# Second attention on 64x64 tiles: maxima first, Newton roots, straight code, sums as accumulator outputs

## The diff under test

Scores, projected values and the sums of squares of the queries go in tiles of 64 rows and 64 columns, without block-diagonal copies; even and odd heads have a bank of scores each. The subtraction and the scaling are taken into the exponent: an activation for every head, with the inverse norm as scale and the negative scaled maximum (made by GpSimd) as bias, read straight from the scores' bank, and its sum over the keys is its accumulator output. So a block's scores wait for the exponents of the block before. The inverse norms of the queries come from an integer guess and three Newton steps on GpSimd, for a chunk at once. Squares, gains and scaling of the keys, and the normalization of the output rows, go from VectorE to GpSimd; one of the two products of the rotation stays in its bank. All five engines follow an order of four equal phases a chunk, one for each block, in which the transposes lag by one block and the output by two. In the lattice TensorE's product of a step stands in front of the spread of a later one. The loops of the lattice, the second attention and the experts are written out.

```diff
-        bd_store = [prod_bd[:, 0:4 * CT], lat_w[:].rearrange("p a d -> p (a d)")]
-        k_bd = [m[:, 0:2 * CT].rearrange("p (b h s) -> p b h s", b=CB, h=2) for m in bd_store]
-        v_bd = [m[:, 2 * CT:4 * CT].rearrange("p (b h s) -> p b h s", b=CB, h=2) for m in bd_store]
+        kT2 = [prod_bd[:, n * CT:(n + 1) * CT] for n in range(2)]
+        vT2 = [prod_bd[:, n * CT:(n + 1) * CT] for n in (2, 3)]
...
+        q_neg = sb("q_neg", [P, CHUNK_BLOCKS * HEADS])
+        q_rms2 = [q_rms[:], x_tok[:, 2]]
+        q_neg2 = [q_neg[:], x_tok[:, 3]]
+        q_root_y, q_root_t = x_tok[:, 0], x_tok[:, 1]
...
@@ GpSimd @@
-            with pool.Fori(0, CHUNKS // 2 - 2) as i:
-                order.enter(i, P_LAT)
+            for i in range(0, CHUNKS // 2 - 2):
                 lattice_step(i * 2 + 3, 1, True, True, True)
                 lattice_step(i * 2 + 4, 0, True, True, True)
-            order.leave(CHUNKS // 2 - 2)
             lattice_step(CHUNKS - 1, 1, True, False, True)
...
-            def q_root(c, j, first):
-
+            def q_root(c, par):
+
+                pool.wait_ge(q_rms_in, c + 1)
+                for step in range(NEWTON_STEPS):
+                    order(pool.tensor_tensor(q_root_t, q_root_y, q_root_y, ALU.mult))
+                    order.wait()
+                    order(pool.tensor_tensor(q_root_t, q_root_t, q_var[:], ALU.mult))
+                    order.wait()
+                    order(pool.tensor_scalar(q_root_t, q_root_t, -0.5, 1.5, ALU.mult, ALU.add))
+                    order.wait()
+                    to = q_rms2[par] if step == NEWTON_STEPS - 1 else q_root_y
+                    order(pool.tensor_tensor(to, q_root_y, q_root_t, ALU.mult))
+                    order.wait()
+                pool.tensor_scalar(q_neg2[par], q_rms2[par], -1.0, None, ALU.mult).then_inc(q_rms_out, 1)
+
+            def exp_bias(c, par, j):
                 if j == 0:
-                    pool.wait_ge(q_rms_in, c + 1)
-                if not first:
-                    pool.wait_ge(att2_dr_ready, c * CHUNK_BLOCKS + (j - CHUNK_BLOCKS + 1))
-                at = slice(j * HEADS, (j + 1) * HEADS)
-                pool.tensor_tensor(q_rms[:, at], q_var[:, at], half_neg[:, 0:HEADS],
-                                   ALU.pow).then_inc(q_rms_out, 1)
-
-            def scale(c, j):
-
-                pool.wait_ge(q_rms_out, c * CHUNK_BLOCKS + (j + 1))
-                pool.wait_ge(att2_d_ready, c * CHUNK_BLOCKS + (j + 1))
-                pool.tensor_tensor(heads(j), heads(j), over_keys(q_rms[:, j * HEADS:(j + 1) * HEADS]),
-                                   ALU.mult).then_inc(att2_dr_ready, 1)
+                    pool.wait_ge(q_rms_out, c + 1)
+                for h in range(2):
+                    pool.wait_ge(att2_m_ready, (c * CHUNK_BLOCKS + j) * 2 + h + 1)
+                    pool.tensor_tensor(heads_of(p_neg[:, j % 2], h), heads_of(p_max[:, j % 2], h),
+                                       heads_of(q_neg2[par][:, j * HEADS:(j + 1) * HEADS], h),
+                                       ALU.mult).then_inc(att2_b_ready, 1)
 
...
+            def phase(b, j):
+                exp_bias(b, b % 2, j)
+                if j == 0 and b > 1:
+                    out_norm(b - 2)
+                if j == 2 and b + 1 < CHUNKS:
+                    key_finish(b + 1)
+                if j == 3 and b + 1 < CHUNKS:
+                    q_root(b + 1, (b + 1) % 2)
+                if b > 0 or j >= 1:
+                    softmax_divide(*lag(b, j, 1))
+                if j == 0 and b + 1 < CHUNKS:
+                    key_square(b + 1)
+                if j == 2 and b > 0:
+                    out_rows(b - 1)
+
...
@@ TensorE @@
+                    if i > 0 or back:
+                        before, n = (c, i - 1) if i > 0 else (c - 1, DOUBLES - 1)
+                        pe.wait_ge(z_ready, dve_z(before, n))
+                        if on_pool(n):
+                            pe.wait_ge(zp_ready, pool_z(before, n))
+                        lattice(par if i > 0 else 1 - par, n)
                     if i + 2 < DOUBLES or front:
                         pe.wait_ge(z_ready, dve_z(c, i))
                         if on_pool(i):
@@ -1163,13 +1204,6 @@
                             if i + 2 == DOUBLES:
                                 pe.wait_ge(wT_ready, c + 2)
                             spread(1 - par, i + 2 - DOUBLES)
-                    if i > 0 or back:
-                        before, n = (c, i - 1) if i > 0 else (c - 1, DOUBLES - 1)
-                        if not front and i + 2 >= DOUBLES:
-                            pe.wait_ge(z_ready, dve_z(before, n))
-                        if on_pool(n):
-                            pe.wait_ge(zp_ready, pool_z(before, n))
-                        lattice(par if i > 0 else 1 - par, n)
...
             def scores(c, par, j, first=False):
                 n = c * CHUNK_BLOCKS + j
                 if j == 0:
-                    pe.wait_ge(kbd_ready, c * 2 + 2)
+                    pe.wait_ge(kT_ready, c + 1)
                     pe.wait_ge(q_sum_ready, (c + 1) * PAIRS)
                 if not first:
-                    pe.wait_ge(att2_d_ready, n)
+                    pe.wait_ge(att2_e_ready, n)
+                pe.sem_inc(pe_gate, 1)
                 for half in range(2):
-                    mm(bank[4 + half][:], ident_bf[:], mask_bf[:], start=True, stop=False,
-                       skip_group_check=True)
+                    for h in range(2):
+                        at = slice(h * SEQ, (h + 1) * SEQ)
+                        mm(score_heads[h][half * SEQ:(half + 1) * SEQ, :], ident_bf[at, at], mask_bf[at, :],
+                           start=True, stop=False, skip_group_check=True)
                 for p in range(PAIRS):
-                    for b2 in range(2):
-                        toks = (2 * j + b2) * SEQ
-                        ins = mm(bank[4 + p // 4][b2 * SEQ:(b2 + 1) * SEQ, (p % 4) * P:(p % 4 + 1) * P],
-                                 qr[par][p][:, toks:toks + SEQ], flat(k_bd[par][:, 2 * j + b2]),
-                                 start=False, stop=(p % 4 == 3), skip_group_check=True)
+                    for half in range(2):
+                        for h in range(2):
+                            at = slice(h * D, (h + 1) * D)
+                            toks = slice((2 * j + half) * SEQ, (2 * j + half + 1) * SEQ)
+                            ins = mm(score_heads[h][half * SEQ:(half + 1) * SEQ, p * SEQ:(p + 1) * SEQ],
+                                     qr[par][p][at, toks], kT2[par][at, toks],
+                                     start=False, stop=(p == PAIRS - 1), skip_group_check=True)
                 ins.then_inc(att2_s_done, 1)
 
+            def value_proj(c, par, j, free=True):
+
+                if j == 0:
+                    pe.wait_ge(vT_ready, c + 1)
+                if free:
+                    pe.wait_ge(pT_ready, (c * CHUNK_BLOCKS + (j - 1)) * 2)
+                pe.sem_inc(pe_gate, 1)
+                for h in range(2):
+                    for r in range(2):
+                        at = slice(r * D, (r + 1) * D)
+                        ins = mm(values_ps[r][h * SEQ:(h + 1) * SEQ, :],
+                                 vT2[par][at, (2 * j + r) * SEQ:(2 * j + r + 1) * SEQ],
+                                 wo_w[at, h].rearrange("p a d -> p (a d)"), start=True, stop=True)
+                ins.then_inc(vw_done, 1)
+
...
-            def q_norms(c, p):
-                if p == 0:
-                    pe.wait_ge(vbd_ready, c * 2 + 2)
+            def q_norms(c, p, first=False):
                 pe.wait_ge(q_sq_ready, c * PAIRS + (p + 1))
-                ins = norms(p)
+                if p == 5 and not first:
+                    after(pe, o_read, c - 1)
+                if p == 0 and not first:
+                    pe.wait_ge(q_rms_in, c)
+                for j in range(CHUNK_BLOCKS):
+                    at = norm_at + j * HEADS + 2 * p
+                    for half in range(2):
+                        toks = j * P + half * SEQ
+                        ins = mm(bank[0][half * SEQ:(half + 1) * SEQ, at:at + 2], q_sq[:, p % 2, toks:toks + SEQ],
+                                 head_of[:], start=(p == 0 and j == 0), stop=True, skip_group_check=True)
...
+            def phase(b, j, par, prev, front, more):
                 f = b + 1
+                scores(b, par, j, not prev and j == 0)
+                if j < 3 and front:
+                    queries(f, 1 - par, 2 * j + 2)
+                if j == 3 and more:
+                    queries(f + 1, par, 0)
+                value_proj(b, par, j, prev or j >= 2)
+                if j == 2 and more:
                     chunk_T(f + 1)
+                if j == 3 and front:
+                    keys_T(f, more)
+                if j < 3 and front:
+                    q_norms(f, 2 * j + 1)
+                    q_norms(f, 2 * j + 2)
+                if prev or j >= 2:
```

(230 more changed lines are left out.)

419 lines of the change are left out of this document (120 added, 299 removed).

## The program it belongs to

```python
q = x @ wq.T                                  # 16 heads of 64
kv = x @ wkv.T
k, v = (kv[..., :N_KV * D_HEAD], kv[..., N_KV * D_HEAD:])
...
q = _rmsnorm(_rope(q), q_norm_w)
k = _rmsnorm(_rope(k), k_norm_w)
...
scores = jnp.einsum('bqgtd,bqgsd->bqgts', q, k) * scale
scores = jnp.where(mask[None, None, None], scores, NEG)
attn = jax.nn.softmax(scores, axis=-1)
out = jnp.einsum('bqgts,bqgsd->bqgtd', attn, v)
...
return out @ wo.T
```

## The kernel as it stood

| | before |
|---|---|
| time, median of 3 (lowest, highest) | 2293.44 us (2290.63, 2295.67) |
| profiled execution: its own time, span of the trace | 2290.73 us, 2288.6 us |
| TensorE matmul, weight load | 2171.9 us (95%), 1650.6 us (72%) |
| VectorE | 1585.6 us (69%) |
| ScalarE | 1144.9 us (50%) |
| GpSimd | 552.9 us (24%) |
| mean granted TensorE clock | 0.979 |

### Its profile

One profiled execution on the slowest core, in us unless ns is written; L12 is line 12 of the kernel. 1 busy time (PEld: TensorE's weight loads), 2 busy tenths in 40 slices (PEclk: granted clock), 3 DMA queues, 4 the chain that ended last, 5 costly groups with the idle time before them and its releaser, 6 DMA issues.

```text
span 2288.6 us, 42684 instructions
## 1 busy us (share of the span) xinstructions
PE 2171.9 (95%) x15312; PEld 1650.6 (72%) x15344; DVE 1585.6 (69%) x2673; ACT 1144.9 (50%) x2231; POOL 552.9 (24%) x616
## 2 busy tenths in 40 slices
PE   6999999999999999999999999998998998999697
PEld 4777777777777777777777777765556676776465
DVE  4666666666666666666666667756666798998566
ACT  2555555555555555555555555545663343444365
POOL 3100000100100100010010011016774565666433
PEclk9999999999999999999999999999997999999799
DMA  3000000000000000000000000000000000000000
GB/s 96 3 3 2 4 2 3 4 2 3 4 2 3 3 2 3 3 2 3 2 4 3 2 4 2 1 1 1 2 0 1 1 2 2 1 2 1 1 8 13
DMA packets 58009, 11.56 MB, mean 5 GB/s; under 512 B 55136, under 2 KB 56864, under 8 KB 57632
## 3 DMA queue, kind: packets, MB, share of 16 engines
q1 hardware_dynamic: 57887, 9.89, 2.5%
HBM read 8.83 MB, written 1.05 MB: 4 GB/s over the span
## 4 chain that ended last, share of the span: by engine, by line
PE 68%; issue 12%; DVE 9%; POOL 7%; ACT 3%; SPq 0%; POOLq 0%; DVEq 0%; DMA 0%; ACTq 0%
PE bank L936 21%; PE bank L929 14%; PE bank L931 14%; PE bank L921 6%; PE bank L913 2%; PE bank L1130 1%; DVE rope_s L2323 1%; DVE p_max L2267 1%; DVE zT L2320 1%; DVE p_sum L2284 1%; DVE p_sc L2274 1%; POOL p_sc L735 1%; POOL q_rms L785 1%; PE bank L1285 1%; POOL q_sq L735 1%
## 5 line engine op out<-in xcount | busy, mean ns | idle before, releaser
L1962 DVE SCALAR_TENSOR_TENSOR prod_bd<-bank,neg_b,abar 128x450 f32<-128x450 f32 x684 | 468.3, 685 | 441.1 <-PE bank L936 429.0
L1491 ACT ACTIVATE ah_sb<-bank 128x450 f32<-128x450 f32 x684 | 373.3, 546 | 632.7 <-PE bank L931 632.4
L936 PE MATMUL bank<-ah_sb,w_s 128*128 128x450 f32 x1368 | 628.4, 540 | 0.0
L929 PEld LDWEIGHTS bank<-mix,h_sb 128*128 128x128 f32 x2736 | 466.1, 189 | 192.8 <-issue 178.3
L929 PE MATMUL bank<-mix,h_sb 128*128 128x150 f32 x2736 | 581.3, 294 | 0.7 <-ACT h_sb L1487 0.7
L931 PE MATMUL bank<-mix,h_sb 97*128 97x150 f32 x2736 | 574.7, 291 | 0.0
L1487 ACT ACTIVATE h_sb<-bank 128x512 f32<-128x512 f32 (+1 forms) x684 | 406.3, 595 | 65.2 <-PE bank L921 38.7
L931 PEld LDWEIGHTS bank<-mix,h_sb 97*128 97x128 f32 x2736 | 436.5, 190 | 0.0
L921 PE MATMUL bank<-w_hl,y_hl 128*128 128x512 f32 (+1 forms) x684 | 423.5, 620 | 7.2 <-DVE y_hl L1954 7.2
L1971 DVE TENSOR_REDUCE sT<-prod_bd 128x900 f32 (+1 forms) x342 | 372.6, 1089 | 40.5 <-DVE prod_bd L1962 16.2
L583 POOL COPY pT<-p_sc 75x144 f32<-75x144 f32 x172 | 51.8, 329 | 1032.3 <-PE bank L913 1026.3
(11 more groups left out here) (348 smaller groups left out, 2676.3 us busy)
## 6 DMA issues: line engine op xcount, KB each, us to landing
p_sc<-in_x_dram SPq DMA_DIRECT2D x42, 56.2 KB, 2.0
p_sc<-in_x_dram SPq DMA_DIRECT2D x44, 28.1 KB, 2.3
lat_w<-in_lat_w_dram SPq DMA_DIRECT2D x1, 1024.0 KB, 4.9
vw<-in_q_w_dram SPq DMA_DIRECT2D x1, 1024.0 KB, 5.4
out_dram<-hN SPq DMA_DIRECT2D x8, 128.0 KB, 1.9
rows<-in_rows_dram SPq DMA_DIRECT2D x1, 516.0 KB, 3.6
pT<-in_w_blocks_dram SPq DMA_DIRECT2D x1, 512.0 KB
vw<-in_e_w_dram SPq DMA_DIRECT2D x1, 512.0 KB, 5.3
```

Source lines behind the costliest of these rows:

```text
L929: nc.tensor.matmul(ah_ps[pair][:, at:at + 2 * V], h0_sb[:, k % 2, 0, chans], mix[:, 0], start=(q == 0), stop=False, skip_group_check=True)
L936: nc.tensor.matmul(z_ps[pair][:, 0:PAIR_V], w1_s[:], ah_sb[:, pair, :], start=True, stop=True).then_inc(z_done, 1)
L1491: nc.scalar.activation(ah_sb[:, pair, :], ah_ps[pair][:, 0:PAIR_V], ACT.Copy).then_inc(ah_ready, 1)
L1962: vec.scalar_tensor_tensor(prod[:, k % 2, pair].rearrange("p (j v) -> p j v", v=V), z_ps[pair][:, 0:PAIR_V].rearrange("p (j v) -> p j v", ...
```

## Forecast, written ahead of the run

It took scores waiting for the previous block's exponents on ScalarE to bound the second attention: 49 us a chunk, +26 us over seven to eight chunks, less about 7 us from straight code, giving 2312 us, between 2250 and 2352.

## On the chip

The kernel now needs 1.0% more time.

The changed kernel takes 2316.34 us (median of 4 runs, 2316.14 to 2316.67) against 2292.07 us: a ratio of 1.0104, with a 95% interval of 1.0086 to 1.0121. It is slower by about 24 us. From trace to trace the span grows by 26.3 us, from 2288.6 to 2314.9 us.

What follows compares the result with a forecast made beforehand.

Steps and rivals of the forecast that it cites:

- the ring: Second attention: a block's scores wait for the previous block's exponents; exponents, copies and square, scores, maxima, bias make 12.3 us.
- ScalarE would set the pace: Second attention: ScalarE rises from 20.2 to 46 us a chunk, and the wait for exponents makes 49 us a chunk.
- The price of an accumulator output: Second attention's exponents: reading one out was assumed to cost 0.20 us, so 0.47 us each, 30 us a chunk.
- a nearly free accumulator: Strongest way to the other side: block 9 to 10 us, PE and ACT under 40 us, about 2245 us; faster 0.34.
- straight code gives back 7 us: Written-out code removes stalls like the 4.4 us PE lacks in the second attention's second stretch, about 7 us in all.
- +26 - 7 = +19 us: Second attention's longer blocks cost +26 us over seven to eight chunks; straight code gives back about 7 us.
- four tiles of 64x64 work at once: Second attention's value projection on 64x64 tiles: if four run at once, PE falls to about 38 us a chunk.
- TensorE's 38 us: Second attention: TensorE's busy time a chunk falls from 43.7 to about 38 us if four tiles run at once.
- The over-sized reads: Second attention's accumulator outputs, assumed at 0.20 us each on top of 0.27 us, giving 7.5 us of exponents a block.
- some 3.5 us a chunk: Second attention: the lengthening expected from 12.3 us a block, 49 us a chunk; over seven to eight chunks +26 us.
- 46 us for a chunk: Second attention before the change: a chunk of 512 tokens takes about 46 us, PE and DVE both filling it.

Runs made afterwards that it cites:

- both undone: Changed kernel with VectorE summing the exponents again and the Newton steps behind the fourth division: 2255.16 us against 2290.33 us of the kernel before, ratio 0.9839.

## Looking back

### Why the prediction was right, and which of its terms were off

**The main cause.** The change is slower because it puts the exponents of a block into the ring that frees the scores' banks, and makes each exponent dearer by reading an accumulator. Before, the banks were free 2.70 us after VectorE's first maximum started, and no wait of the scores for VectorE shows in the trace:

```profile
1843.57 1.27 DVE L2267 TENSOR_REDUCE p_max<-bank 128x8 f32<-128x512 f32 x2
...
1844.98 1.29 DVE L2274 TENSOR_TENSOR p_sc<-bank,p_max 128x512 f32<-128x512 f32 x2
```

After the change they wait for sixteen exponents, each with a read behind it: in one block (scores at 1899.6 us) the banks are free 9.4 us after the first maximum started, and the exponents are 6.1 us of that. With the sums back on VectorE alone the kernel took 2270.49 us, 0.9928 of the time before instead of 1.0104: the accumulators cost about 40 us, more than the whole loss of 24 us. Two further costs come below, the Newton steps on GpSimd (about 20 us) and TensorE's new order in the lattice (8 to 10 us). If the three add up, the rest of the change gains some 45 us.

**That ScalarE would set the pace: right, through the ring and not by being full.** The forecast was 46 us of ScalarE a chunk, 12.3 us a block, 49 us a chunk. Measured were 39 us, 11.85 us and 47.4 us. Scores waited for exponents in 24 of the 32 blocks; in most of the others TensorE had just waited for a division. The parts of the ring, forecast and measured in the mean of 31 blocks: exponents 7.5 us and 6.1 us; copies and a square between the halves 1.8 us and 1.7 us; scores, maxima and bias 3 us and 3.3 us; and 0.7 us from the last exponents to the next scores that the forecast did not have, more than half of it the wait in the fourth block of a chunk.

**The price of an accumulator output: mis-sized.** It was taken as 0.20 us on top of 0.27 us. Read by durations that looks right, for the read lasts 0.23 us; but it overlaps with its neighbours, and what counts is the time from start to start: 0.38 us with the read, 0.29 us without, so 0.09 us. Sixteen exponents hold the ring for 6.1 us, not 7.5 us. The page ScalarE: Activation LUTs of the Trainium skill (What ACT_TABLE_LOAD costs) gives an activation with constant scale and bias 186 ns and 0.833 ns an element, and about 93 ns more for each of the two that is read for every row: for 64 elements and both an estimate of 425 ns. The trace agrees with 431 to 436 ns in the mean, but without reads they start 0.29 us apart.

**A term that was missing: the Newton steps.** The forecast did not count them at all. They take GpSimd 4.9 us in the fourth phase of a chunk, ahead of a division that the transposes, and behind them the next scores, wait for. With the steps behind the division alone the kernel took 2294.05 us, 1.0015 of the time before: about 20 us. With both undone it took 2255.16 us, 0.9839 of the time before; that is near the 2245 us and the 9 to 10 us a block that the forecast gave for a nearly free accumulator.

**A second term that was missing: TensorE's clock.** TensorE now stands still in most blocks. Behind some of these waits, the 3.5 us for the division among them, its granted clock was 0.50 (1.2 GHz) instead of 1.00 (2.4 GHz), and from the first matmul of a block's scores to its first exponent it took 4.03 us instead of 2.54 us. The mean of 31 blocks is 3.33 us: an estimate from these numbers is 0.8 us a block, some 25 us in all. Parts of the prices above are this clock, since with the sums back on VectorE the mean fell to 2.96 us and with the Newton steps moved to 3.04 us. No run changed the clock alone.

**That straight code gives back 7 us: not shown by itself, but the trace is for it.** In the second attention the kernel before had one turn of the loop in which TensorE stood still for 3.92 us, with the granted clock at 0.50 behind it. The wait, the two chunks on either side of the turn, and the next chunk, in the kernel before:

```profile
1921.36 0.63 PE L1209 MATMUL bank<-mask_bf,ident_bf 128*128 128x512 bf16 x1 [3.92 <-issue]
```

```profile
1872.04:1921.36 49.32, 43.13 (x422) 32.53 (x426) 43.53 (x70) 20.85 (x34) 33.71 (x16) 0.99 0.01 2
1921.36:1969.91 48.55, 45.74 (x422) 34.42 (x426) 40.55 (x66) 19.59 (x33) 26.53 (x14) 0.94 0.01 1
1969.91:2015.27 45.36, 43.14 (x423) 32.52 (x426) 42.06 (x68) 20.06 (x34) 29.95 (x15) 1.00 0.01 1
```

The two at the turn are together some 7 us longer than two others, and the changed kernel's chunks there take 47.9 us each, like their neighbours (47.8 to 48.1 us). Whether writing out the loops alone would give the 7 us back was not tried. From the first scores to the last the changed kernel takes 18 us more, with no such turn in it; the forecast was +26 - 7 = +19 us.

**An edit that was not priced: the lattice's order.** The first scores came 6.5 us later, counted from the begin of the lattice. With TensorE's old order there, and the loops still written out, a chunk of the lattice took 26.13 us again instead of 27.30 us, the first scores came 10 us earlier than in the changed kernel, and the kernel took 2306.14 us, 1.0070 of the time before.

**That four tiles of 64x64 work at once: right, and TensorE's 38 us by luck.** Eight tiles of projected values take 1.09 us at a granted clock of 1.00: four start within 0.02 us, the other four 0.47 us later. A block before had four products over the full array in 1.98 us, half a microsecond each. The page TensorEngine Tiling (Array Packing) of the Trainium skill (Overview) has four independent tiles of that size, and the trace agrees. TensorE came down to the 38 us a chunk that were forecast, but only because the mean clock was 0.86: with the sums on VectorE and the Newton steps moved there is a chunk at a clock of 1.00, and TensorE is busy for 33.5 us of it.

**How much was luck.** That the exponents would take over the pace, and that this would outweigh the gains, was forecast and came. That 2312 us lay so near to 2316.34 us was luck. The over-sized reads (1.4 us a block) made up for the Newton steps and for the clock; the lattice's order, which was not priced, made up the rest. The forecast's own sum also took some 3.5 us a chunk where 49 us less 46 us make 3 us, and 46 us for a chunk that took 45.1 us in the mean.

### What to carry to other kernels

When an operation is fused into an earlier one, ask which buffer the fused operation now holds: from the first maximum the subtraction freed the scores' banks after 2.7 us, sixteen fused exponents with their reads after 9.4 us. Price small instructions by the distance of their starts, not by their lengths, and multiply by the number that stands in the ring: 0.09 us a read became 40 us. On an engine that follows a fixed order, look at what stands in front of the operation that others wait for; moving thirteen small operations behind one division gave back 20 us. And when TensorE begins to wait, look at its granted clock: the work behind the wait can be slower too. Edits that look like a detail, as the order of two products, need a price of their own.

### What the runs showed of the hardware

An accumulator output of ScalarE shows in the trace as a separate instruction of 0.19 to 0.32 us, which moves the start of the next activation by 0.09 us. A 128x64 exponent with scale and bias read for each row lasts 0.43 us and can start every 0.29 us; with constant scale and bias and an accumulator read behind it, every 0.24 us. Four matmuls on tiles of 64x64 start within 0.02 us of each other. Behind waits of 3.5 us (changed kernel) and 3.92 us (kernel before) TensorE's granted clock was 0.50; in the changed kernel the way from a block's scores to its exponents then took 4.03 us instead of 2.54 us.
